# Sparse attention of layer 2: the loop over batches written out, with steps of the next batch set between those of the present one

### Which function is being tuned?

```python
logits = sigmoid(einsum('bth,eh->bte', X, Wr))                 # X: 4 x 512 x 128, 8 experts
topk_vals, topk_I = top_k(logits.transpose(0, 2, 1), 64)
Xg = take_along_axis(X, idx_flat[:, :, None], axis=1).reshape(B, E, k, H)
Q, K, V = split(einsum('beki,eij->bekj', Xg, Wqkv), 3, axis=-1)
Q = concatenate([_rope(Q[..., :64], topk_I), Q[..., 64:]], axis=-1)
K = concatenate([_rope(K[..., :64], topk_I), K[..., 64:]], axis=-1)
M = topk_I[..., :, None] >= topk_I[..., None, :]
A = softmax(where(M, einsum('bekd,bemd->bekm', Q, K) / sqrt(128), -inf))
AV = einsum('bekm,bemd->bekd', A, V) * topk_vals[..., None]
out = zeros((B, T, H)).at[batch, idx_flat].add(einsum('bekj,eji->beki', AV, Wo))
```

### Which lines change?

The loop is replaced by a straight list of four batches. On TensorE the gather of the next batch is split in two halves, set before the rotated transposes and before the scores; the turned weights follow the scores, and the projection of the next batch goes ahead of the putting back of the present one. VectorE and ScalarE are ordered to match, the tiles `taken` and `v` have two buffers, and waits on the reuse of buffers are added. Nothing is done for a fifth batch.

```diff
-        taken = sb("taken", [P, PAIRS, G])
+        taken = sb("taken", [P, 2, PAIRS, G])
-        v = sb("v", [P, PAIRS, D])
+        v = sb("v", [P, 2, PAIRS, D])
             @block.scalar
...
-                with act.Fori(0, B // 2) as pair:
-                    for half in range(2):
...
+                copy_unrotated(0)
+                for b in range(B):
+                    ahead = b + 1 < B
+                    if ahead:
+                        copy_taken(b + 1, 0)
+                    copy_turned(b, 0)
+                    copy_turned(b, 1)
+                    if ahead:
+                        copy_taken(b + 1, 1)
+                    exponentials(b)
+                    if ahead:
+                        copy_weights(b + 1, 0)
+                    act.wait_ge(probs_turned, b + 1)
+                    if b >= 1:
+                        act.wait_ge(av_done, b)
+                    act.activation(probsT[:, :], psT[:, :], ACT.Copy).then_inc(pt_ready, 1)
+                    if ahead:
                         copy_taken_turned(b + 1)
+                        copy_weights(b + 1, 1)
+                        copy_weights(b + 1, 2)
+                    act.wait_ge(av_done, b + 1)
+                    if b >= 1:
+                        act.wait_ge(result_done, b)
+                    act.activation(avT[:, :], psS[:, :], ACT.Copy).then_inc(av_ready, 1)
+                    if ahead:
+                        copy_weights(b + 1, 3)
+                        copy_unrotated(b + 1)
             @block.tensor
...
-                gather(0)
+                gather(0, 0)
+                gather(0, 1)
                 turn_weights(0)
                 turn_taken(0)
-                with pe.Fori(0, B // 2) as pair:
-                    for half in range(2):
...
+                project(0)
+                for b in range(B):
+                    ahead = b + 1 < B
+                    if ahead:
+                        gather(b + 1, 0)
+                    turn_rotated(b, 0)
+                    turn_rotated(b, 1)
+                    if ahead:
+                        gather(b + 1, 1)
+                    score_pairs(b)
+                    if ahead:
                         turn_weights(b + 1)
+                    turn_probs(b)
+                    if ahead:
                         turn_taken(b + 1)
+                    attend(b)
+                    project_out(b)
+                    if ahead:
+                        project(b + 1)
+                    put_back(b)
             @block.vector
...
                 make_onehots(0)
                 weigh_onehots(0)
+                make_onehots(1)
+                for b in range(B):
+                    c = Chain(dve, vec, b * VEC)
+                    rotate(b, c)
+                    if b >= 1:
+                        dve.wait_ge(out_done, b)
+                        add_to_stream(dve, core, b - 1, psA[:, 1, :], added)
+                    if b + 1 < B:
                         weigh_onehots(b + 1)
+                    dve.wait_ge(scores_done, b + 1)
...
+                    if b + 2 < B:
+                        make_onehots(b + 2)
+                    dve.wait_ge(result_done, b + 1)
...
+                dve.wait_ge(out_done, B)
+                add_to_stream(dve, core, B - 1, psA[:, 1, :], added)
```

More of the change, by code:

```diff
@@ L2775, in _, with copy_taken @@
             def _(act):
[L2776 to L2788, removed]
+                def copy_taken(b, j):
+                    act.wait_ge(taken_done, b * 2 + j + 1)
+                    act.activation(taken[:, b % 2, 2 * j:2 * j + 2, :],
+                                   psA[:, j, 0:2 * G].rearrange("p (a g) -> p a g", a=2),
+                                   ACT.Copy).then_inc(taken_ready, 1)
@@ L2790, in copy_taken_turned, with copy_weights @@
+                def copy_weights(b, t):
+                    act.wait_ge(weights_turned, b * TB + t + 1)
+                    if b >= 2 and t == 0:
+                        act.wait_ge(out_done, b - 1)
+                    act.activation(weightedT[:, b % 2, :, t * P:(t + 1) * P],
+                                   psQ[:, t, :].rearrange("p (a k) -> p a k", a=PAIRS),
+                                   ACT.Copy).then_inc(wt_ready, 1)
                 def copy_taken_turned(b):
                     act.wait_ge(taken_turned, b + 1)
-                    act.activation(takenT[:, :], psT[:, :], ACT.Copy).then_inc(tt_ready, 1)
@@ L2794, in _ @@
-                copy_taken(0)
-                copy_weights(0, 0)
-                copy_taken_turned(0)
-                with act.Fori(0, B // 2) as pair:
-                    for half in range(2):
[L2799 to L2818, removed]
-                        copy_taken_turned(b + 1)
@@ new lines, in copy_taken_turned, with copy_unrotated @@
+                    if b >= 1:
+                        act.wait_ge(qkv_done, b)
+                    act.activation(takenT[:, :], psA[:, 0, :], ACT.Copy).then_inc(tt_ready, 1)
+                def copy_unrotated(b):
+                    act.wait_ge(qkv_done, b + 1)
+                    if b >= 1:
+                        act.wait_ge(qk_turned, b * 2)
+                    for j in range(2):
+                        act.activation(qk[:, :, j, 2 * ROT:D], psQ[:, :, j * D + 2 * ROT:(j + 1) * D], ACT.Copy)
+                    if b >= 2:
+                        act.wait_ge(av_done, b - 1)
+                    act.activation(v[:, b % 2, :, :], psQ[:, :, 2 * D:3 * D], ACT.Copy).then_inc(rest_ready, 1)
@@ new lines, in copy_turned, with exponentials @@
+                def copy_turned(b, j):
+                    act.wait_ge(qk_turned, b * 2 + j + 1)
+                    if b >= 1 and j == 0:
+                        act.wait_ge(scores_done, b)
+                    act.activation(qkT[:, j, :], (psT, psS)[j][:, :], ACT.Copy).then_inc(qkt_ready, 1)
+                def exponentials(b):
+                    act.wait_ge(bias_ready, b + 1)
+                    if b >= 1:
+                        act.wait_ge(probs_turned, b)
+                    for a in range(PAIRS):
+                        last = act.activation(probs[:, a * P:(a + 1) * P], psS[:, a * P:(a + 1) * P], ACT.Exp,
+                                              bias=neg_max[:, a:a + 1], scale=SCALE, accum_out=sums[:, a:a + 1])
+                    last.then_inc(probs_ready, 1)
@@ new lines, in _ @@
+                for j in range(2):
+                    copy_taken(0, j)
+                for t in range(TB):
+                    copy_weights(0, t)
+                copy_taken_turned(0)
+                copy_unrotated(0)
[11 more added lines that the diff above has]
+                    act.wait_ge(probs_turned, b + 1)
+                    if b >= 1:
+                        act.wait_ge(av_done, b)
+                    act.activation(probsT[:, :], psT[:, :], ACT.Copy).then_inc(pt_ready, 1)
+                    if ahead:
+                        copy_taken_turned(b + 1)
+                        copy_weights(b + 1, 1)
+                        copy_weights(b + 1, 2)
+                    act.wait_ge(av_done, b + 1)
+                    if b >= 1:
+                        act.wait_ge(result_done, b)
[3 more added lines that the diff above has]
+                        copy_unrotated(b + 1)
@@ L2821, in _, with gather @@
             @block.tensor
             def _(pe):
-                def gather(b):
+                def gather(b, j):
                     pe.wait_ge(onehot_ready, b + 1)
-                    for a in range(PAIRS):
+                    if b >= 1:
+                        if j == 0:
+                            pe.wait_ge(result_ready, b - 1) if b >= 2 else None
+                            pe.wait_ge(tt_ready, b)
+                        elif b >= 2:
+                            pe.wait_ge(added, b - 1)
+                    for a in (2 * j, 2 * j + 1):
@@ L2827, in gather @@
                         for t in range(TB):
-                            last = pe.matmul(psA[:, a // 2, (a % 2) * G:(a % 2 + 1) * G],
+                            last = pe.matmul(psA[:, j, (a % 2) * G:(a % 2 + 1) * G],
                                              onehot[:, t, a * P:(a + 1) * P], xg[:, b * TB + t, :],
                                              start=t == 0, stop=t == TB - 1)
-                        if a % 2:
-                            last.then_inc(taken_done, 1)
+                    last.then_inc(taken_done, 1)
@@ L2834, in turn_weights @@
                 def turn_weights(b):
                     pe.wait_ge(weighted_ready, b + 1)
+                    if b >= 1:
+                        pe.wait_ge(rest_ready, b)
+                        pe.wait_ge(rot_ready, b * 2)
                     for t in range(TB):
@@ L2844, in turn_taken, with project @@
                     for a in range(PAIRS):
-                        last = pe.transpose(psT[:, a * P:(a + 1) * P], taken[:, a, 0:D], core.ident)
```

(151 more changed lines are left out.)

### What does the profiler show before the change?

One profiled execution on the slowest core, in us unless ns is written; L12 is line 12 of the kernel. 1 busy time (PEld: TensorE's weight loads), 2 busy tenths in 40 slices (PEclk: granted clock), 3 DMA queues, 4 the chain that ended last, 5 costly groups with the idle time before them and its releaser, 6 DMA issues. The chain is left out here.

```text
span 1827.6 us, 29754 instructions
## 1 busy us (share of the span) xinstructions
PE 1440.6 (79%) x10385; PEld 1013.1 (55%) x10385; DVE 1044.4 (57%) x3022; ACT 814.2 (45%) x1790; POOL 368.4 (20%) x554
## 2 busy tenths in 40 slices
PE   2778896898999889969999999979936347764297
PEld 1445453465666566656667676648932126642187
DVE  4656653778776677534555655544138763346743
ACT  1456663466656655526555555535622013321110
POOL 1222221543232333100000000051063300011030
PEclk8799998899999998989999999989977558975599
DMA  4242222000000000022000000025632000020010
GB/s 121 52 149 74 75 53 82 21 22 22 22 22 22 1 22 22 1 67 92 1 1 1 1 1 1 1 86 148 173 114 113 0 1 1 0 69 9 29 34 24
DMA packets 58155, 79.89 MB, mean 44 GB/s; under 512 B 8052, under 2 KB 46494, under 8 KB 56094
## 3 DMA queue, kind: packets, MB, share of 16 engines
q1 hardware_dynamic: 55198, 72.28, 13.6%
q0 software_dynamic: 2816, 5.77, 1.1%
HBM read 53.53 MB, written 17.04 MB: 39 GB/s over the span
## 5 line engine op out<-in xcount | busy, mean ns | idle before, releaser
L1589 DVE TENSOR_REDUCE L0a_neg_max<-L0a_psA 128x1 f32<-128x512 f32 (+3 forms) x256 | 109.2, 485 | 76.6 <-PE L0a_psA L1417 72.5
L2434 PE MATMUL L0f_psR<-arena,L0f_hT 128*128 128x512 f32 x192 | 104.9, 646 | 14.1 <-ACT L0f_hT L2308 11.1
L1388 ACT ACTIVATE arena<-L0a_psB 128x512 f32<-128x512 f32 (+1 forms) x192 | 90.8, 525 | 56.4 <-PE L0a_psB L1442 56.3
L2248 POOL TENSOR_TENSOR L0f_qk<-L0f_qk,L0f_part 128x512 f32<-128x512 f32 x64 | 81.0, 1266 | 151.8 <-DVE L0f_part L2516 151.8
L1790 ACT ACTIVATE L1a_probs<-L1a_psS,L1a_neg_max 128x512 f32<-128x512 f32 (+3 forms) x128 | 67.1, 527 | 71.2 <-DVE L1a_neg_max L2019 71.2
L1414 PE MATMUL L0a_psA<-L0a_k_stack,L0a_q_stack 96*128 96x512 bf16 (+3 forms) x256 | 68.3, 318 | 32.3 <-DMA L0a_k_stack<-L0a_k_rows 22.2
L2505 DVE TENSOR_REDUCE L0f_norms<-L0f_squares 128x8 f32<-128x512 f32 x64 | 43.7, 683 | 76.6 <-ACT L0f_squares L2313 76.5
L1885 PE MATMUL L1a_psS<-L1a_xT,L1a_proj 128*128 128x512 f32 (+3 forms) x256 | 85.0, 454 | 0.0
L1438 PE MATMUL L0a_psB<-L0a_q_stack,L0a_k_stack 99*128 99x512 bf16 (+3 forms) x256 | 66.7, 313 | 17.9 <-ACT L0a_q_stack L1380 17.8
L2255 POOL TENSOR_TENSOR L0f_qk<-L0f_qk,L0f_inv_norm 128x512 f32<-128x512 f32 x64 | 65.3, 1042 | 71.0 <-DVE L0f_inv_norm L2538 71.0
L1910 PE MATMUL L1a_psO<-L1a_probsT,L1a_proj 128*128 128x512 f32 (+3 forms) x256 | 78.1, 450 | 0.9 <-ACT L1a_probsT L1797 0.9
(11 more groups left out here) (532 smaller groups left out, 3785.4 us busy)
## 6 DMA issues: line engine op xcount, KB each, us to landing
arena<-in_L1f_up SPq DMA_DIRECT2D x46, 258.0 KB, 2.6
arena<-in_L3f_gate_up SPq DMA_DIRECT2D x4, 1536.0 KB, 12.3
L0a_q_rows<-L0a_parts SPq DMA_DIRECT2D x36, 128.0 KB, 2.5
L0a_q_stack<-L0a_q_rows SPq DMA_DIRECT2D x48, 96.0 KB
L0a_k_stack<-L0a_k_rows SPq DMA_DIRECT2D x48, 96.0 KB
L0f_v_over<-L0f_v SPq DMA_DIRECT2D x8, 520.0 KB, 5.8
L0f_v_over<-L0f_v SPq DMA_DIRECT2D x8, 390.0 KB, 3.8
arena<-in_L1a_qkv SPq DMA_DIRECT2D x1, 3072.0 KB, 10.5
```

The source lines that it names most:

```text
L1388: act.activation(probs[:, n % PSLOTS, unit_at[u]:unit_at[u] + unit_width_t(u)], psB[:, u, 0:unit_width_t(u)], ACT.Exp).then_inc(probs_read ...
L1589: last = dve.tensor_reduce(neg_max[:, n % 2, i:i + 1], psA[:, m % 2, at:at + (i + 1) * P], AX, ALU.max, negate=True)
L2248: pool.tensor_tensor(at, at, part[:, n % 2, :], ALU.add).then_inc(added_swapped, 1)
L2434: last = pe.matmul(ps, hT[:, t * P:(t + 1) * P], w["wqkv"][:, l, "qkv".index(kind), :], start=True, stop=True)
```

### How long did it take before?

| quantity | us |
|---|---|
| median of three runs | 1826.77 |
| the profiled execution, its own time | 1829.44 |
| the profiled execution, span of the profile | 1827.6 |
| the changed block: first one-hot (line 2910) to start of the last addition to the stream (line 169) | 1496.9 to 1618.3 |
| start of the first rotated transpose (line 2867) in the first and last batch | 1516.4 and 1597.9 |
| TensorE busy in 1538 to 1565, one turn of the loop | 22.16 of 27.00 |
| VectorE and ScalarE busy in the same stretch | 9.73 and 8.52 |

### Did it help?

The kernel now needs 1.5% less time.

The changed kernel takes 1801.8 us, the median of four runs (1793.8 to 1805.18), against 1827.81 us before (four runs). The ratio is 0.9848 with a 95% interval of 0.9832 to 0.9864, so it is faster, by 26.0 us by the medians. The profiled execution took 1805.18 us, with a span of 1803.4 us.

The account below looks back on a forecast made before the run. TensorE was taken to bound the block, busy 22.16 us of a turn of about 27.2 us. Three turns of 4.3 us (about 13) and about 8 us in the last batch made 21 us, so 1806 us, between 1799 and 1816.

Parts of the forecast that it names:

- TensorE bounds the block, and the waits go: In each turn of the loop: waits of 3.1, 0.7 and 0.3 us go; after what is given back, net 2.6 us.
- The clock falls less: 1.7 us a turn: In transposes and scores behind the rotation's wait: 5.5 us at clock 0.56 loses up to 2.4 us; 1.7 counted as won.
- The last batch: about 8 us: At the block's end: 6.4, 1.9, 0.7 and 3.1 us go, softmax 2.8 and probabilities' copy 0.7 appear; about 8 won.
- The sum: Over the whole block: three turns give about 13 us and the last batch about 8, together 21 us, so 1806 us.
- The way to slower: In every turn, many short waits keep the clock at 0.65: 31.5 us a turn, about 1832 us; chance of slower 0.04.

### Why was the prediction right, and which of its terms were not?

**The main cause.** The gain comes from TensorE no longer standing idle for the rotated Q and K: the next projection now goes ahead of the putting back, which covers the rotation. With both halves of the next gather put back behind the scores, so that the putting back alone stood in between, a turn behind the first batch still took 20.7 us with no wait for the rotation. The idle time gone is worth two things of about the same size, and both were measured. With the order of before, the loop written out and no fifth batch, a turn took 27.0 us; with useless matmuls put into its waits it took 24.1, so 2.9 us are the clock alone; in the changed kernel it takes 20.6, so 3.5 us more come with the waits covered. Over the block, from the turned weights behind the first gather to its end, the steps from the kernel before are 110.7, 110.9, 100.4 and 87.3 us: nothing for the dropped work, 10.4 for the clock and 13.1 for the order that covers the waits.

**TensorE bounds the block, and the waits go.** Right. The prediction took away 4.1 us of waits a turn (for the rotation, the copies of Q and K, and the result), gave back about 1.0 for the softmax and let the wait for the attended values grow by 0.5. The softmax wait came, at 0.8 us, and 0.2 us for the probabilities; the attended values wait 0.8 us as before, so ScalarE's extra copies ahead of them cost TensorE nothing. Net 3.1 us and not 2.6.

**The clock falls less: 1.7 us a turn.** Right in kind, too small: the useless matmuls alone gave 2.9 us a turn. The prediction priced a stretch of 5.5 us at a clock of 0.56 at up to 2.4 us and counted 1.7 of it; it left out that the first half of the gather behind it ran slow as well (the trace of before shows 0.72 in the 3.6 us that follow). Three turns gave 79.95 - 62.8 = 17.2 us where 13 were forecast: 4.4 in the first, 6.3 and 6.5 in the others. In the first the clock of before had fallen less, to 0.80 over the 8.6 us behind its wait, against 0.61 to 0.63 in the later batches. The Trainium skill, in "TensorE: Matmul & The Clock Gate", Part 1, says that half rate is the default state and that activity releases it; the traces agree: with the waits filled by matmuls of no use the granted clock stayed at 1.00, and without them it was 0.87 over a turn.

**The last batch: about 8 us.** This is the step that failed: it gave 6.0 us, 24.6 before and 18.6 after. The prediction laid the softmax bare for 2.8 us and the copy of the probabilities for 0.7, and counted those waits (2.53 and 0.69 came), but not what they do to the clock behind them: 0.57 to the end of the block, where before it was 1.00. With those waits and the next ones filled by useless matmuls the last batch of the changed kernel took 14.8 us, 3.8 less. Part of the 3.8 was made good by a gain that was not counted either: the scores of the last batch, slow before (2.6 us), took 1.5. The dropped fifth batch is worth little for the same reason: its gather covered the softmax and kept the clock up. With it left out and the order kept, the kernel gained 2.6 us by the medians (ratio 0.9986, with an interval of 0.9971 to 1.0), and nothing in the block behind the first gather, though some 9 us of matmuls went.

**The sum.** 1806 us was forecast and 1801.8 measured, inside the range: the turns gave 4 us more, and the last batch 2 us less; what is left, some 2 to 3 us of the 26.0 between the medians, lies in the first gather, which varies by itself, outside the block, and in the spread of the runs. The sum was close in part by luck, because the two errors have opposite signs; both are the same thing, the clock's answer to a wait, counted too low where a wait was taken away and not at all where one was laid bare.

**The way to slower**, a clock of 0.65 in every turn from many short waits, did not happen: three waits of 0.8, 0.8 and 0.2 us in a turn left it at 1.00.

### What carries over to other kernels?

When the engine that bounds a stage waits on a chain of other engines, look for work of its own that does not depend on that chain and put it right behind the step that starts the chain; here a projection ahead of the putting back, with the copies and turned tokens that it needs, gives a later turn of 20.7 us against 20.6 without the finer interleaving of the gather, which adds only in the first batch, where that cover is missing (26.9 against 21.5 us). That one step was not tried alone on the kernel before. Price a wait of TensorE with the slow stretch behind it in the trace, and do so too for each wait that the change lays bare. Work that looks useless may cover a wait: before counting its time as won, read what will end the wait that it leaves.

### What did the runs show of the hardware?

Adding work shortened the time: 14 matmuls a batch that nobody reads made the kernel 11.7 us faster (1825.97 to 1814.29 us). Behind waits of 2.5 to 2.7 us the granted clock was 0.56 to 0.80, by batch and by the stretch read (5.5 to 13 us long), a mean over its two levels of 1.2 and 2.4 GHz; with waits of 0.2 to 0.8 us in a turn it stayed at 1.00, the level of 2.4 GHz. In the last batch of the changed kernel the mean was 0.57 over 11.5 us, so the level was 1.2 GHz for most of them; TensorE was busy for 9.88 us of these and waited 0.69, 0.69 and 0.79 us between its steps. Waits of that size left the clock up where it was up, and stand there while it stays down. What part of this keeps the clock down was not tried: the run that filled the last batch's waits filled the long one and the short ones together, and its clock was 1.00 throughout.
